# First cross attention of a two-layer block: loads on two queues, statistics moved into the prologue, another order of copies and exponentials

**Trace summary.** One profiled execution on the slowest core, in us unless ns is written; L12 is line 12 of the kernel. 1 busy time (PEld: TensorE's weight loads), 2 busy tenths in 40 slices (PEclk: granted clock), 3 DMA queues, 4 the chain that ended last, 5 costly groups with the idle time before them and its releaser, 6 DMA issues. The chain is left out here.

```text
span 792.4 us, 15860 instructions
## 1 busy us (share of the span) xinstructions
PE 630.7 (80%) x5506; PEld 438.3 (55%) x5539; DVE 569.8 (72%) x1440; ACT 489.6 (62%) x1423; POOL 391.0 (49%) x436
## 2 busy tenths in 40 slices
PE   1747778778999986986899998699699999997242
PEld 0425555345666664553567666555477777776112
DVE  2454666878999974645999998555577777777396
ACT  1524666576889973324989998432577777774243
POOL 6626665798999941109999997010101111111202
PEclk9887999999999999998999999999999999998665
DMA  6700000001001001011001101000000000000001
GB/s 201 163 1 1 1 1 1 8 21 22 22 22 34 22 22 58 1 27 24 22 21 28 23 22 25 11 1 1 1 1 2 1 1 3 1 2 1 1 0 53
DMA packets 20218, 17.26 MB, mean 22 GB/s; under 512 B 7234, under 2 KB 15884, under 8 KB 20044
## 3 DMA queue, kind: packets, MB, share of 16 engines
q1 hardware_dynamic: 20140, 16.26, 8.3%
HBM read 8.91 MB, written 1.05 MB: 13 GB/s over the span
## 5 line engine op out<-in xcount | busy, mean ns | idle before, releaser
L1131 ACT ACTIVATE pc<-PS,nb,rsq 128x128 f32<-128x128 f32 x256 | 114.1, 464 | 2.7 <-DVE nb L1469 2.1
L761 PE MATMUL PS<-wqkv,hB 128*128 128x512 f32 x192 | 104.9, 631 | 8.0 <-DVE rsin L1455 4.8
L1189 ACT ACTIVATE pc<-PS,nb 128x256 f32<-128x256 f32 x128 | 59.0, 473 | 45.0 <-DVE nb L1619 45.0
L450 POOL TENSOR_TENSOR rsk<-btmp,neghalf 128x8 f32<-128x8 f32 x32 | 60.5, 1890 | 5.9 <-POOL btmp L445 5.9
L769 PEld LDWEIGHTS PS<-ident,rot 128*128 128x128 f32 x256 | 31.6, 143 | 53.1 <-issue 33.7
L1619 DVE TENSOR_REDUCE nb<-PS 128x2 f32<-128x512 f32 x64 | 40.8, 680 | 25.0 <-PE PS L943 25.0
L450 POOL TENSOR_TENSOR rsq<-btmp,neghalf 128x8 f32<-128x8 f32 x32 | 53.1, 1661 | 6.2 <-POOL btmp L445 6.2
L1478 DVE TENSOR_TENSOR pc<-pc,rden 128x512 f32<-128x512 f32 x64 | 53.8, 841 | 2.2
L555 POOL TENSOR_TENSOR rot<-rot,rsin 128x512 f32<-128x512 f32 x32 | 40.6, 1270 | 27.1 <-DVE rsin L1455 27.1
L1131 ACT ACTIVATION_READ_ACCUMULATOR pc<-PS,nb,rsq 128x1 f32 x256 | 53.8, 210 | 0.0
L769 PE MATMUL PS<-ident,rot 128*128 128x128 f32 x256 | 39.7, 279 | 16.7 <-POOL rot L561 16.2
(11 more groups left out here) (226 smaller groups left out, 1717.8 us busy)
## 6 DMA issues: line engine op xcount, KB each, us to landing
V<-V SPq DMA_DIRECT2D x48, 128.0 KB, 2.2
wqkv<-in_L_ffn_wqkv SPq DMA_DIRECT2D x2, 768.0 KB, 5.0
out<-x SPq DMA_DIRECT2D x4, 256.0 KB, 2.3
x<-in_x SPq DMA_DIRECT2D x1, 768.0 KB, 5.4
ctxT<-in_ctxT SPq DMA_DIRECT2D x1, 768.0 KB, 7.3
w<-in_L_ffn_w SPq DMA_DIRECT2D x2, 341.0 KB
ctxs<-in_ctx SPq DMA_DIRECT2D x1, 576.0 KB, 6.5
gel<-in_bands SPq DMA_DIRECT2D x1, 512.0 KB, 7.1
```

The lines of the kernel that those rows point to most:

```text
L450: return tt(dst, tmp, neghalf[:, 0, 0:tmp.shape[1]], ALU.pow)
L761: i = mm(ps, hB[:, b % 2, j * P:(j + 1) * P], wqkv[:, w * INNER:(w + 1) * INNER], start=True, stop=True)
L1131: i = af(pc[:, g % 2, par, c * P:(c + 1) * P], c_bank(g, par)[:, c * P:(c + 1) * P], ACT.Exp, bias=nb[:, g % 2, at], scale=rsq[:, g % 8, 2 ...
L1189: i = af(pc[:, u % 2, par, n * S:(n + 1) * S], c_bank(u, par)[:, n * S:(n + 1) * S], ACT.Exp, bias=nb[:, u % 2, par * 2 + n:par * 2 + n + ...
```

**Old kernel.**

| | us |
|---|---|
| median of 3 runs | 792.9 (790.19 to 793.98) |
| profiled execution, its time | 794.17 |
| profiled execution, its span | 792.4 |
| PE busy | 630.7 (80%) |
| DVE busy | 569.8 (72%) |
| ACT busy | 489.6 (62%) |
| POOL busy | 391.0 (49%) |

**Reference program.**

```python
def cross_attention(x, latents, mask, ...):      # called with (ctx_768, layernorm(x), mask, ...)
    xn = layernorm(x, ln_x_g, ln_x_b)            # the context
    ln = layernorm(latents, ln_l_g, ln_l_b)      # the tokens
    q = ln @ Wq.T
    kv = concatenate([xn @ Wkv.T, ln @ Wlkv.T], axis=1)
    k, v = split(kv)                             # 2 heads of 64
    attn = (rmsnorm(q, qn_g) * SCALE) @ rmsnorm(k, kn_g).T
    attn = softmax(where(full_mask, attn, -max))
    return (attn @ v) @ Wo.T + bo
x = x + cross_attention(ctx, layernorm(x), mask, ...)
x = x + two_layers_of_local_attention_and_ffn(layernorm(x), ...)
x = x + second_cross_attention(layernorm(x), ctx, ...)
x = x + quantised_ffn(layernorm(x), ...)
```

**Change tried.** The diff, cut to its core:

```diff
-A_MID = [["qk", "kc"], ["W"]]
-A_END = [["ctx", "lat0", "lat1"], ["t"]]
+A_MID = [["qk", "kc"], ["t", "W"]]
+A_END = [["ctx", "lat0", "lat1"], []]
...
@@ block.sync
-            load(colA[:, 0:1], col(t_in["L0_xattn_ln_l_g"]), "ld_A")
...
@@ block.gpsimd
-            pool.wait_ge(sem("ld_A"), A_LOADS * 16)
-            a_rstd(0)
-            for b in range(2):
-                a_context(b)
-                a_bias(b)
-            a_norm(0)
-            a_rstd(1)
-            a_context(2)
+            a_rstd(0)
+            rest_of_constants()
+            a_rstd(1)
+            a_norm(0)
+            pool.wait_ge(sem("ld_A"), A_LOADS * 16)
+            a_bias(0)
             a_norm(1)
+            a_rstd(2)
+            a_bias(1)
             a_bias(2)
-            a_rstd(2)
...
@@ block.scalar, a_step
-                if u + 1 < A_UNITS:
-                    a_exps(u + 1, 1)
                 if u < A_UNITS:
                     for par in range(2):
                         a_copy(u, par)
...
                 if u + 1 < A_UNITS:
-                    a_exps(u + 1, 0)
+                    for par in range(2):
+                        a_exps(u + 1, par)
+                for name, b in a_pieces(A_MID, u):
+                    if name == "t":
+                        a_take(name, b)
...
-            act.wait_ge(sem("ld_A"), A_LOADS * 16)
-            act.wait_ge(sem("gains"), 1)
-            act.wait_ge(sem("const"), N_CONST)
+            def column(dst, name):
+                act.dma_start(dst, t_in[name].rearrange("(n o) -> n o", o=1)).then_inc(sem("ld_col"), 16)
...
+            nc.scalar.preload_act_table_set("exp_and_others")
+            act.wait_ge(sem("ld_col"), COLUMNS_A * 16)
...
@@ block.vector
+            def a_first_context(b):
+
+                for j in range(2):
+                    t = b * 2 + j
+                    i = ts(xn[:, j, :], ctxs[:, t, :], mvc[:, t, 0:1], rstdA[:, 1, t:t + 1], ALU.subtract, ALU.mult)
+                i.then_inc(sem("A_xn"), 1)
...
-                if u + 1 < A_UNITS:
-                    a_scale(u + 1, 1)
-                if u % A_STEPS == 0:
-                    if b + 3 < B:
-                        a_latents(b + 3)
-                elif 1 <= b <= B:
-                    a_residual(b - 1)
-                if u < A_UNITS:
+                if u % A_STEPS == 0 and u < A_UNITS:
                     a_outputs(u)
                 if u + 1 < A_UNITS:
                     a_scale(u + 1, 0)
+                if u % A_STEPS and u < A_UNITS:
+                    a_outputs(u)
+                if u + 1 < A_UNITS:
+                    a_scale(u + 1, 1)
+                if u % A_STEPS and 1 <= b <= B:
+                    a_residual(b - 1)
                 if u + 2 < A_UNITS:
                     a_max(u + 2)
+                if u % A_STEPS == 0 and b + 3 < B:
+                    a_latents(b + 3)
...
-                if u < 2:
-                    a_stats(2, 8 + 4 * u, 12 + 4 * u)
```

More of the change, by code:

```diff
@@ L46 @@
 LN_PARTS = [(0, 4), (4, 8), (8, T)]
+COLUMNS_A = 8
 BIG = 1e28
@@ L50 @@
 FIRST = 1
-N_CONST = 10
-A_LOADS = 13
+N_CONST = 6
+A_LOADS = 5
 QCH = [(0, 128), (128, 128), (256, IQ - 256)]
@@ L425, in _ @@
             tt, ts = nc.gpsimd.tensor_tensor, nc.gpsimd.tensor_scalar
-            for m in (ident, identb, pick, ones, neghalf):
+            for m in (ident, neghalf, identb, pick, ones):
                 nc.gpsimd.memset(m[:], -0.5 if m is neghalf else 1.0 if m is ones else 0.0).then_inc(sem("const0"), 1)
@@ L430, in _, with rest_of_constants @@
                 nc.gpsimd.affine_select(out=m[:], in_=m[:], compare_op=ALU.not_equal, fill=1.0, base=0,
-                                        pattern=[[-1, P]], channel_multiplier=1).then_inc(sem("const"), 1)
+                                        pattern=[[-1, P]], channel_multiplier=1).then_inc(sem("ident"), 1)
             nc.gpsimd.affine_select(out=pick[:], in_=pick[:], compare_op=ALU.not_equal, fill=1.0, base=0,
[L433 to L440, removed]
+                                    pattern=[[-1, B], [0, P]], channel_multiplier=1).then_inc(sem("pick"), 1)
+            nc.gpsimd.memset(maskb[:], 0.0).then_inc(sem("pick"), 1)
+            def rest_of_constants():
+                nc.gpsimd.memset(negr[:], -ROUND).then_inc(sem("const"), 1)
+                nc.gpsimd.memset(wgu[:, :, 2, :], 1.0).then_inc(sem("const"), 1)
+                nc.gpsimd.memset(am2[:], 0.0).then_inc(sem("const"), 1)
+                nc.gpsimd.memset(V2[:], 0.0).then_inc(sem("const"), 1)
+                nc.gpsimd.memset(hB[:], 0.0).then_inc(sem("const"), 1)
+                nc.gpsimd.memset(kTB[:, :, :, 0:WINDOW], 0.0).then_inc(sem("const"), 1)
             def rsqrt(dst, src, tmp, lift, op, tmp_sem, nth, scale=None):
@@ L660, in a_make @@
                 elif name == "ctx":
+                    pe.wait_ge(sem("ld_A"), A_LOADS * 16)
                     a_wait_copied(b, "t")
@@ L730, in a_step @@
                     a_make(name, b)
-            pe.wait_ge(sem("const"), N_CONST)
-            pe.wait_ge(sem("ld_A"), A_LOADS * 16)
+            pe.wait_ge(sem("ident"), 2)
             for name, b in A_FIRST[:-1]:
@@ L1087, in a_step @@
                 for name, b in a_pieces(A_MID, u):
-                    if name != "W":
+                    if name in ("qk", "kc"):
                         a_take(name, b)
                 if u + 1 < A_UNITS:
-                    a_exps(u + 1, 0)
+                    for par in range(2):
[3 more added lines that the diff above has]
+                        a_take(name, b)
                 for name, b in a_pieces(A_END, u):
                     a_take(name, b)
-            act.wait_ge(sem("ld_A"), A_LOADS * 16)
-            act.wait_ge(sem("gains"), 1)
-            act.wait_ge(sem("const"), N_CONST)
+            def column(dst, name):
+                act.dma_start(dst, t_in[name].rearrange("(n o) -> n o", o=1)).then_inc(sem("ld_col"), 16)
+            column(colA[:, 0:1], "L0_xattn_ln_l_g")
+            column(colA[:, 1:2], "L0_xattn_ln_l_b")
+            column(colA[0:DC, 2:3], "L0_xattn_ln_x_g")
+            column(colA[0:DC, 3:4], "L0_xattn_ln_x_b")
+            for h in range(HA):
+                column(colA[h * DH:(h + 1) * DH, 4:5], "L0_xattn_qn_g")
+                column(colA[h * DH:(h + 1) * DH, 5:6], "L0_xattn_kn_g")
+            nc.scalar.preload_act_table_set("exp_and_others")
+            act.wait_ge(sem("ld_col"), COLUMNS_A * 16)
             for name, b in A_FIRST[:-1]:
                 a_take(name, b)
-            for par in (1, 0):
+            for par in range(2):
                 a_exps(0, par)
@@ L1323, in a_max @@
                 b, j = u // A_STEPS, u % A_STEPS
-                for par in (1, 0):
+                for par in range(2):
                     dve.wait_ge(s_full[par], u + 1)
                     red(mx[:, u % 2, par:par + 1], c_bank(u, par).unsqueeze(1), AXX, ALU.max, negate=True).then_inc(sem("A_mx"), 1)
-                    dve.wait_ge(sem("A_mx"), u * 2 + 2 - par)
-                    if par:
+                    dve.wait_ge(sem("A_mx"), u * 2 + 1 + par)
+                    if not par:
                         dve.wait_ge(sem("A_rq"), b + 1)
```

28 lines of the change are left out of this document (17 added, 11 removed).

**Predicted.** No engine bounds the kernel; stage A loses time to a late start, a hole and TensorE's waits. Gains 5.4 + 11.7 + 4.0 + 11.5 = 32.6 us make 794.17 into 761.6, 763.1 with slack, median 762; range 756 to 771.

**Outcome.** The kernel now needs 3.5% less time.

The changed kernel takes 766.67 us (median of 4 executions, 766.2 to 767.89) against 792.92 (790.19 to 793.98) in the same comparison: a ratio of 0.965, with a 95% interval of 0.961 to 0.969. Its profiled execution took 767.89.

What follows compares the result with a forecast made beforehand.

Steps and rivals of the forecast that it cites:

- Second term, the hole: Stage A, turn of unit 1 to unit 2: TensorE's pause goes, 16.48 us become 4.79, 11.7 us saved.
- The legs: Steady batch of stage A: four TensorE legs become 4.87, 2.17, 2.62 and 1.87, period 11.53 for 13.95 us.
- Rival 1: Stage A's batch is bound by the loop through squares and norms: 767, or 772.5 if all leg gain is lost; chance 0.2.
- lost slack: Stage A's legs have little slack left: 0.3 us added for each of five batches, 761.6 to 763.1.
- The prologue: Start to turn of unit 0: earlier roots and table load out of the way save 5.4 us, turn at 30.7.
- the sentence on GpSimd's order: Prologue: most constants run behind the first roots and cost nothing; without this cover at most 4.2 us.
- The step of unit 0: Turn of unit 0 to unit 1: left at 9.09 us, at TensorE's lower clock, no gain.
- my own range: 756 to 766 us for the forecast case, chance 0.6; its low end includes 2.3 us for unit 0 at full clock.
- The first rule weighed: Prologue, ScalarE: a drain of about 1.38 us after the table load would give 1.4 us more, 760.6.
- Rival 2: Prologue: tokens do not come earlier, tiles 4 to 7 still land at 16.20; 2.3 us less gained, 764.3; chance 0.12.
- Behind stage A: After unit 12's products: GpSimd is the limit and the chain moves as a whole; no further gain or loss taken.
- the range over all cases: 756 to 771 us, leaving out the end of rival 1 and rivals 3 and 4.

Runs made afterwards that it cites:

- Experiment 1: The kernel before, with GpSimd's roots of tiles 8 to 15 moved behind its step of unit 1: 782.62 us, ratio 0.985.
- experiment 3: The changed kernel with the old loads, constants and statistics, and GpSimd's roots of tiles 8 to 15 behind its step of unit 1: 768.7 us, ratio 0.968.
- experiment 7: The changed kernel with the piece `t` back at the end of the odd step, the rest as changed: 768.96 us, ratio 0.968.
- experiment 8: The changed kernel with one exponential ahead of ScalarE's two copies again, the rest as changed: 778.96 us, ratio 0.980.
- experiment 4: The changed kernel, with GpSimd waiting for `xn` before it sets the other constants: 764.61 us, ratio 0.963; second run of the same code 764.0, ratio 0.960.
- experiment 5: The changed kernel with GpSimd's wait for `xn` behind V2's memset, so only the memsets of `hB` and `kTB` come later: 762.87 us (one execution).
- experiment 6: The changed kernel again, unaltered, on another chip as control: 765.09 us, ratio 0.962.
- experiment 10: The kernel of experiment 4 with 40 and 20 unread turns of a constant added on TensorE ahead of unit 0's turn: 761.77 us, ratio 0.959.
- experiment 9: The kernel of experiment 4 with the eight column loads back on SyncE's queue, ahead of the rest of the tokens: 765.09 us, ratio 0.963.
- experiment 2: The changed kernel with `t` back in `A_END` and the old step orders on ScalarE and VectorE: 778.5 us, ratio 0.980.

**Why the prediction was right, and where it was off.**

**Second term, the hole: right, for a cause that I named too narrowly.** 11.69 for 11.7, and 4.02 for 4.0 behind it. I wrote that "roots of part 2 need only statistics that are done before unit 0", as if the moved statistics were what fills the hole. Experiment 1 keeps them late and the hole is gone. The statistics moved ahead are worth the 1.9 us that TensorE waits in experiment 3.

**The legs: right.** Forecast 4.87, 2.17, 2.62, 1.87; measured 4.88, 2.18, 2.61, 1.88. Rival 1, that the loop through squares and norms would bind, did not come. There was more room than the 0.2 us that I had worked out: in the batch shown above GpSimd's norms of the context's keys end at 84.01, and TensorE turns these keys at 84.79, 0.8 us later. Of the 1.5 us that I added for lost slack, 0.3 was used (53.12 for 52.8). Experiments 7 and 8 show what two parts of the new order are worth: 0.90 and 2.15 us a batch.

**The prologue: the term was mis-sized,** 2.0 us for 5.4. The step of the forecast that failed is the sentence on GpSimd's order, which costed the constants behind the first roots at nothing while "VectorE still waits for the rest of the tokens". VectorE is not waiting then. It makes `hn`, and one of the two instructions took 2.99 us beside the memsets. That is 2.4 of the 3.4 us that were lost: without the memsets there (experiment 4) the first product comes 2.4 us earlier, and the bound of 4.2 us that I gave this cover if it were gone would have held it. The other 1.0 goes with TensorE's clock, which I had left as it was in the kernel before: there the second batch's first projection took 1.10 us, here 2.04. What decides that is open, for the two traces of experiment 4, of the same code, have one value each, and their turns of unit 0 lie 1.6 us apart. So that 30.67 meets the forecast's 30.7 is partly luck. The Trainium skill (SBUF — State Buffer, Who interferes with whom) has the rule that I left out: a `tensor_scalar` in a two-port mode and a GpSimd operation take one shared pair of ports as an exclusive lock, and the loser fully blocks. With that the traces agree: 2.99 us against 0.34 for the same instruction, and an end 0.15 us behind the last memset of the row, with three in the row and with one (experiment 5). That `hn` runs in such a mode is shown by no row. The traces add that the waiting instruction can stay out through several GpSimd instructions that follow each other; what decides whether it gets in between two of them is open.

**The step of unit 0: 9.89 for 9.09.** I left it as it was, at the lower clock of TensorE. In the trace shown the slower level lasted until about 42.7, and equal code took 8.33 (experiment 6). The 2.3 us which my own range held for "the start of unit 0 at full clock" are really there to be had: 6.86 in experiment 10, 6.91 in experiment 5.

**The first rule weighed,** the drain of a table load that would have made the estimate 760.6. In the changed kernel nothing tells of it: the load stands at 5.16 with nothing before it, and ScalarE's next work comes 7.88 us later. But the rows of the kernel before show no such drain behind its load. Its load runs from 15.95 to 17.23, begun 0.10 us after TensorE's transposes end (15.21 + 0.64), and the first taking follows at once:

```profile
17.25 0.56 ACT L1049 ACTIVATE hT<-PS,colA 128x256 f32<-128x256 f32 x1
```

What a load costs in the middle of other work no run here shows.

**Rival 2, tokens not earlier.** It did not come either. With the columns on SyncE the second tokens' statistics start 2.3 to 2.7 us later (experiment 9). What the second queue saved was issue time: each of the eight issues held SyncE for only 0.43 to 0.60 us, against 2.3 us and more from issue to landing, but they stand in a row ahead of the tokens, 4.41 us in all. The Trainium skill (DMA: Bandwidth & Descriptors, Issuing engines are not separate DMA queues) calls issue time usually small beside the transfer. For each single load here that is so; for the sum of eight loads of 4 bytes a partition it is not.

**Behind stage A: 1.85 us given back where I took nothing.** In the profiled execution 1.7 of them stand between the products of unit 12 and 15, 29.41 us against 27.68. But that place tells little: the stretch takes 29.4 or 29.5 us in five traces and 27.65 to 27.84 in the other eight, at granted clocks of either kind, and in the second trace of the same code it takes 27.83 while the rest behind it is longer instead. From unit 12 to the end, what goes with the time is the clock. The rest of the span behind unit 12's products is 655.3 to 656.4 us in the five traces with a mean granted clock of 0.943 to 0.949 (experiments 1, 2, 3, 5, 7), and 657.4 to 659.5 in the seven at 0.933 to 0.940; the kernel before, at 0.938, had 655.6 and does not fit. Two of the windows from 600 to 760, of experiment 5's kernel and of experiment 4's second run (PE, PEld, DVE, ACT, POOL busy, PEclk, DMA share, GB/s):

```profile
600.00:760.00 160.00, 113.65 (x928) 84.72 (x925) 115.34 (x321) 89.60 (x247) 25.84 (x40) 0.87 0.03 7
```

```profile
600.00:760.00 160.00, 118.33 (x935) 87.15 (x934) 116.04 (x324) 91.56 (x250) 25.55 (x40) 0.84 0.02 6
```

Code that does not differ in this stretch is granted 0.87 or 0.84, and TensorE's busy time is 4.7 us apart (with seven matmuls more in the second window). Executions of one kernel part in the same way: in experiment 7 those with a mean clock of 0.948 took 767.0 and 767.87 us, those with 0.936 and 0.938 took 770.78 and 770.06. That the change makes a low value likelier doesn't show: its 8 executions on record have 0.935 to 0.948, the 21 of the kernel before beside the experiments 0.927 to 0.944. What sets the value in a single execution stays open. A scatter of this size also covers gains like those of experiments 4 and 9 in the medians.

**The sum** came out near the forecast since three of its six terms, 27.2 of the 32.6 us, were right to 0.3. The 766.67 lies inside the range over all cases, 756 to 771, but 0.7 above the end of the forecast's own range, 756 to 766. It stands where I had put rival 1 (767), whose mechanism did not come. The misses, 3.4, 0.8 and 1.9 us, all point the same way; the 1.5 us added for slack, of which the batches used 0.3, made up for some of that by luck.

**What to carry to other kernels.**

A long wait on an engine with a hand-written order has two readings: the data is late, or the wait stands ahead of work that does not need it. Try the second first, for it costs one moved line, and here it was worth 12 us. A leg between two engines could be priced here to a hundredth of a microsecond from its parts if a place in the same trace already runs without the instruction in question (unit 15 here), but if an instruction is put ahead of others, what counts is when its operands come, not its length. And before work is costed at nothing because it lies beside other work, look at what the other engine does in just those microseconds: here VectorE and GpSimd did not run side by side, for 2.4 us.

**What the runs showed of the hardware.**

GpSimd's memsets held a VectorE `tensor_scalar` (128 x 128, float32) through one, two or all three of them: 2.99 us at most, for a median of 0.34. Not every operation of VectorE is held so: the statistics of experiment 4, from 13.59 on, took 0.24 to 0.29 us each, as ever, though GpSimd was in the last of the same memsets until about 14.1.

TensorE's two levels do not always stand in the granted clock. From 8 to 31 us it reads 1.00 both in experiment 4's kernel and in that with added turns:

```profile
8.00:31.00 23.00, 13.92 (x49) 7.69 (x50) 17.87 (x81) 10.05 (x25) 18.54 (x24) 1.00 0.96 260
```

```profile
8.00:31.00 23.00, 16.54 (x99) 11.08 (x97) 18.20 (x81) 11.21 (x28) 18.85 (x24) 1.00 0.93 258
```

Yet the same four matmuls of the first projection took 2.05 us in the one (after a start with nothing to do) and 1.10 in the other (after 40 turns), which fits 1.2 and 2.4 GHz. Later it does show: from 36 to 42 us the changed kernel's reads 0.50, where unit 0's products took 1.98 us for 1.09. In a stretch behind pauses, the level is read more safely from the lengths of like instructions.
